# An attention block and a mixture of experts on one core: the causal mask of the first score pass moved from TensorE to one fused VectorE operation per head and query tile

## The chip, the cores and the metric

The kernel runs on 1 core of one Trainium2 chip. The metric is the device time of one execution, in microseconds (us). A core has five engines with a queue of instructions each: PE (TensorE, matrix multiplication), DVE (VectorE), ACT (ScalarE), POOL (GpSimd) and SP (SyncE, which here only issues DMAs). They meet by semaphores. Matmul results land in PSUM, eight banks of 512 float32 columns on 128 partitions; everything else lies in SBUF.

## The reference

```
x: (2, 512, 256), 16 heads of 16
scores = q @ k.T * 0.25
scores = where(triu(k=1), -inf, scores)
attn   = softmax(scores)
x = x + layernorm(attn_block(layernorm(x)))
x = x + layernorm(moe(layernorm(x)))       # shared expert + best of 8 experts, sigmoid gate
```

The softmax is computed with the true maximum of each row, so the kernel needs, for each query and head, the largest score that the causal mask leaves.

## The kernel before

Two batches of 512 rows are worked in eight groups (GROUPS = 8) of four heads, four groups a batch. Each group goes through two passes over its scores.

**First pass** (the maxima). m_scores on PE (L1264) writes scores with the query on the partitions: for head j and query tile qt (128 queries) the scores against the keys 0 to w = 128 (qt + 1). Only keys up to the tile's own diagonal block are computed, so the mask matters in the last 128 of the w columns alone. m_plan (L335) packs the 16 pairs of head and query tile into 11 banks, M_BANKS:

```
return [([0], 3), ([1], 3), ([2], 3), ([3], 3), ([0], 2), ([1], 2), ([2], 2), ([3], 2),
        ([0, 2], 1), ([1, 3], 1), ([0, 2, 1, 3], 0)]
```

Banks 0 to 3 thus hold one head of 512 columns, 4 to 7 one head of 384, 8 and 9 two heads of 256, bank 10 four heads of 128. The matmuls leave their sum open, and one more matmul, of the identity ident_b and the bf16 tile mask (0 or -1e30, L1279 and L1280), adds the mask to the diagonal block of every head in the bank and raises m_filled. On DVE, maxima (L867) takes one tensor_reduce with max per bank (L876) into rmax, one column per head and query tile, and raises m_reduced. There are two PSUM banks for this pass, m_ps[0] and m_ps[1], so bank n is filled only when bank n - 2 is reduced (L1273).

max_transpose (L1282) waits for all 11 banks of the group, transposes rmax, and ACT (L632) and DVE (L882, max_lo) split the negated maxima in two parts; SP copies them as two further rows into q_op, so that the second pass gets scores from which the maximum is already taken.

**Second pass.** st_scores (L1288) computes the transposed scores in five units of two banks each, ACT exponentiates a unit (L619), POOL zeroes what the mask forbids (L519), pv on PE (L1309) multiplies with v, ACT copies out (L626), o_transposes (L1322, L1328) turns it back and DVE normalises (L892, L895).

The order on every engine is written out by hand. Groups 0 to 2 (LAG = 3) run their first pass inside the preparation: between their banks PE, ACT and DVE make the operands q_op and k_op of the other heads (L1372 on PE, L652 on ACT, L967 on DVE). From step s = 3 on, step s does the first pass of group s and the second pass of group s - 3. One step on PE (L1380 to L1425): st unit 0; banks 0, 1; pv 1 and 3 of the group before; max_transpose of step s - 1; bank 2; st 1; pv 2; banks 3, 4; st 2; pv 0; banks 5, 6; st 3; bank 7; o_transposes; bank 8; st 4; banks 9, 10. On DVE (L974): banks 0 to 2; max_lo; banks 3 to 8; normalise; banks 9, 10.

POOL makes the constants before (L478 to L504), among them ident_b, mask, k_rows and k_ones. Helpers mm (L1175) and the split products all have line L1176 in the profile, so its matmuls are told apart by their tiles: ps<-q_op,k_even and ps<-q_op,k_odd are the second pass, and ps<-k_even,q_op and ps<-k_odd,q_op the first.

Of the kernel before, what the change touches and what calls it, by code (L numbers as in the profile page):

```python
# [16 lines left out]
ALU = mybir.AluOpType  # L17
ACT = mybir.ActivationFunctionType
AX = mybir.AxisListType
F32 = mybir.dt.float32  # L20
F32R = mybir.dt.float32r
BF16 = mybir.dt.bfloat16
# [3 lines left out]
P = 128  # L26
NEG = -1e30
# [33 lines left out]
def build_block(nc, x, Wqkv, bqkv, Wout, bout, router_w, w_gate_up, w_down, shared_gate_up, shared_down, out):  # L61
    NB, S, D = x.shape
# [13 lines left out]
    with ctx:  # L76
        def sem(name):
            return ctx.enter_context(nc.semaphore(name))
# [5 lines left out]
        def at(name, shape, dt, offset):  # L84
# [13 lines left out]
        q_op = [at(f"q_op{b}", [P, 8, S], F32R, (32 + 32 * b) * KB) for b in range(NB)]  # L98

        k_op = [[at(f"k_even{b}", [P, 8, S], F32R, (48 + 32 * b) * KB),  # L100
                 at(f"k_odd{b}", [P, 8, S], F32R, (188, 16)[b] * KB)] for b in range(NB)]
# [42 lines left out]
        def little(name, shape, dt, size):  # L144
            t = at(name, shape, dt, small[0])
            n = size
            for k in shape[1:]:
                n *= k
            small[0] += (n + 31) // 32 * 32
            return t  # L150

        ident = little("ident", [P, P], F32, 4)
        ident_b = little("ident_b", [P, P], BF16, 2)
        mask = little("mask", [P, P], BF16, 2)
        mT_hi = little("mT_hi", [16, P], F32R, 4)
        mT_lo = little("mT_lo", [16, P], F32R, 4)
        bqk = little("bqk", [P, 4], F32, 4)
# [9 lines left out]
        rmax = little("rmax", [P, 2, 16], F32, 4)  # L167
# [33 lines left out]
        m_ps = [ps[:, 4 + i, :] for i in range(2)]  # L201
# [28 lines left out]
        m_filled = sem("m_filled")  # L230
        m_reduced = sem("m_reduced")
# [133 lines left out]
        MT_ORDER = [2 * (j % 2) + j // 2 for j in range(4)]  # L365
# [82 lines left out]
        def _(pool):  # L448
            steps = 0

            def step(ins):
                nonlocal steps
                steps += 1
                ins.then_inc(pool_step, 1)
# [7 lines left out]
                                    base=0, pattern=[[-1, P]], channel_multiplier=1))  # L462
# [14 lines left out]
                      allow_small_or_imprecise_dtypes=True).then_inc(consts_ready, 1)  # L477
            step(pool.memset(sel[:, :, :, :].bitcast(F32), 0.0))  # L478
            step(pool.memset(mask[:, :], 0.0))
            step(pool.memset(ident_b[:, :], 0.0))  # L480
            step(pool.memset(k_rows[:, :], 1.0))
            step(pool.memset(v_sb[:, :, :, 16:32], 1.0))
            pool.wait_ge(pool_step, steps)
# [2 lines left out]
            for m, part in ((0, 0), (0, 2), (1, 1), (2, 0), (2, 1), (3, 2)):  # L486
                view = sel_v[:, m, :, 16 * part:16 * part + 16]
                step(pool.affine_select(out=view, in_=view.bitcast(F32), compare_op=ALU.not_equal, fill=1.0,
                                        base=0, pattern=[[-16, 8], [-1, 16]], channel_multiplier=1))
            step(pool.affine_select(out=ident_b[:, :], in_=ident_b[:, :], compare_op=ALU.not_equal, fill=1.0,  # L490
                                    base=0, pattern=[[-1, P]], channel_multiplier=1))
            step(pool.affine_select(out=mask[:, :], in_=mask[:, :], compare_op=ALU.is_ge, fill=NEG,
                                    base=0, pattern=[[-1, P]], channel_multiplier=1))
            step(pool.affine_select(out=k_rows[:, 0:1], in_=k_rows[:, 0:1], compare_op=ALU.is_ge, fill=0.0,
                                    base=63, pattern=[[0, 1]], channel_multiplier=-1))
            step(pool.affine_select(out=k_rows[:, 1:2], in_=k_rows[:, 1:2], compare_op=ALU.is_ge, fill=0.0,
                                    base=-64, pattern=[[0, 1]], channel_multiplier=1))

            for r in (48, 49):
                pool.wait_ge(pool_step, steps)  # L500
                step(pool.affine_select(out=k_ones[:, :], in_=k_ones[:, :], compare_op=ALU.not_equal, fill=1.0,
                                        base=-r, pattern=[[-64, 2]], channel_multiplier=1))
# [19 lines left out]
            for s in range(LAG, GROUPS + LAG):  # L522
                for u in range(5):
                    causal(s - LAG, u)

                    if (s, u) in ((GROUPS + 1, 1), (GROUPS + 2, 0)):
# [12 lines left out]
                               pattern=[[1, P]], channel_multiplier=-1).then_inc(rconsts_ready, 1)  # L539
# [235 lines left out]
        def _(dve):  # L775
# [91 lines left out]
            def maxima(g, banks):  # L867
                for i in banks:
                    heads, qt = m_plan()[i]
                    n = M_BANKS * g + i  # L870
                    w = P * (qt + 1)
                    dve.wait_ge(m_filled, n + 1)
                    if g >= 2:
                        dve.wait_ge(mT_filled, g - 1)
                    c = 4 * MT_ORDER[heads[0]] + qt
                    dve.tensor_reduce(rmax[:, g % 2, c:c + 4 * (len(heads) - 1) + 1:4],  # L876
                                      m_ps[n % 2][:, 0:w * len(heads)].rearrange("p (h c) -> p h c", c=w),
                                      AX.X, ALU.max).then_inc(m_reduced, 1)

            def max_lo(g):  # L880
                dve.wait_ge(mT_act, g + 1)
# [292 lines left out]
        def _(pe):  # L1174
            def mm(o, lhsT, rhs, start, stop):  # L1175
                return pe.matmul(o, lhsT, rhs, start=start, stop=stop)  # L1176
# [87 lines left out]
            def m_scores(g, banks):  # L1264

                b, gi = divmod(g, NG)
                if banks[0] == 0:
                    prepared(f"SK{b}{2 * gi + 1}")
                for i in banks:
                    heads, qt = m_plan()[i]  # L1270
                    n = M_BANKS * g + i
                    if n >= 2:
                        pe.wait_ge(m_reduced, n - 1)  # L1273
                    w = P * (qt + 1)
                    for k, j in enumerate(heads):
                        pair = 2 * gi + j // 2
                        mm(m_ps[n % 2][:, w * k:w * k + w], q_op[b][:, pair, qt * P:qt * P + P],
                           k_op[b][j % 2][:, pair, 0:w], k == 0, False)
                    diagonal = m_ps[n % 2][:, 0:w * len(heads)].rearrange("p (h c) -> p h c", c=w)[:, :, w - P:w]  # L1279
                    mm(diagonal, ident_b[:, :], mask[:, :].unsqueeze(1).to_broadcast([P, len(heads), P]), False, True).then_inc(m_filled, 1)  # L1280

            def max_transpose(g):  # L1282
                pe.wait_ge(m_reduced, M_BANKS * (g + 1))
# [273 lines left out]
```

## Time and profile before

| what | value |
|---|---|
| median of 3 runs | 303.11 us (302.74 to 303.68) |
| the profiled execution: its span, first to last instruction | 301.9 us |
| its own time beside the span | not given; 1.2 us lie between the span and the median |
| PE, DVE, ACT, POOL busy | 256.9, 205.8, 159.8, 105.3 us |
| mean granted TensorE clock | 0.956 of full speed |

The profile is of one execution. A row of the timeline gives the start from the span's first instruction, the duration, and in brackets how long the engine sat idle and who released it; "x2" merges neighbours of one kind. Durations of one engine overlap: the next instruction may start before the one before has ended, so the cost of one among others is read from start to start. Matmul ends are modelled, and a PE that is always busy is not a PE at its peak.

### The profile page before, as it was taken

To read this page: it belongs to the slowest core of one execution; us is meant where nothing else is said; L and a number is where in the kernel's file an instruction comes from. 1 tells how busy PE (TensorE), PEld (TensorE's weight loads), DVE (VectorE), ACT (ScalarE), POOL (GpSimd) and SP (SyncE) were. 2 spreads that over 40 slices of the span, in tenths; PEclk is the share of its full clock that TensorE was granted. 3 is DMA by queue.
4 is the path that set the end of the run, shared out by engine and by line. 5 is a ranking of instruction groups with operands and counts; after the bars stand their busy time and mean duration, and the time that the engine had idled before them with its cause. 6 is when DMAs were issued, how large, how long until landed. Compare 5 with 4: busy or idle time off the path is not lost.

```text
span 301.9 us, 4628 instructions
## 1 busy us (share of the span) xinstructions
PE 256.9 (85%) x1545; PEld 196.1 (65%) x1545; DVE 205.8 (68%) x421; ACT 159.8 (53%) x236; POOL 105.3 (35%) x157
## 2 busy tenths in 40 slices
PE   0669899987999999998889799945879999999940
PEld 0559667654665665674678697844758888888830
DVE  2885766786666775568657828633649999999840
ACT  1313488877565565778461554461645757475400
POOL 1920000001322232335411100724626767676762
PEclk9959999999999999999799989995999999999996
DMA  7899991000744728000196300456213323232100
GB/s 244 185 83 134 134 259 44 4 3 1 257 143 167 279 48 323 3 2 0 12 350 198 115 25 2 171 108 211 103 53 92 109 70 117 66 104 70 53 25 0
DMA packets 20095, 32.97 MB, mean 109 GB/s; under 512 B 1880, under 2 KB 12904, under 8 KB 20072
## 3 DMA queue, kind: packets, MB, share of 16 engines
q1 hardware_dynamic: 17104, 27.28, 34.2%
q0 software_dynamic: 1744, 4.20, 4.5%
q10 hardware_dynamic: 1224, 1.19, 1.2%
q8 instruction: 13, 0.21, 0.3%
q14 instruction: 10, 0.08, 0.1%
HBM read 22.43 MB, written 11.02 MB: 111 GB/s over the span
## 4 chain that ended last, share of the span: by engine, by line
PE 54%; DVE 18%; POOL 9%; DMA 6%; issue 6%; ACT 5%; DVEq 0%; ACTq 0%; POOLq 0%
PE ps L1176 45%; PE ps L1318 5%; POOL rstd L473 4%; POOL xs_dram L547 2%; DVE row_sb L802 2%; DMA xs_dram<-row_sb,pos_u 2%; DVE wsl_lo L1143 2%; DMA row_sb<-L_attn_x 2%; DMA ysh_dram<-ysh_sb,pos_u 1%; DVE stats L792 1%; PE ps L1328 1%; DVE h_sb L1106 1%; PE ps L1345 1%; POOL out L565 1%; ACT pT L619 1%
## 5 line engine op out<-in xcount | busy, mean ns | idle before, releaser
L876 DVE TENSOR_REDUCE rmax<-ps 128x1 f32<-128x512 f32 (+3 forms) x88 | 54.1, 638 | 20.5 <-PE ps L1176 18.5
L519 POOL TENSOR_SCALAR_AFFINE_SELECT pT<-pT 128x512 f32<-128x512 f32 (+1 forms) x40 | 22.0, 552 | 104.5 <-ACT pT L619 104.5
L619 ACT ACTIVATE pT<-ps 128x1024 f32<-128x1024 f32 x40 | 40.7, 1026 | 26.5 <-PE ps L1176 26.5
L1143 DVE TENSOR_TENSOR wsl_lo<-wgu_sb,wsl_hi 128x1024 fp32r<-128x1024 f32 x30 | 37.9, 1270 | 2.6 <-ACT wsl_hi L742 2.6
L473 POOL TENSOR_TENSOR rstd<-var_e,mhalf 128x1 f32<-128x1 f32 (+1 forms) x21 | 26.7, 1271 | 34.6 <-DVE var_e L798 26.6
L646 ACT ACTIVATE silu_sb<-ps 128x512 f32<-128x512 f32 x23 | 13.7, 597 | 43.3 <-PE ps L1176 43.3
L1176 PE MATMUL ps<-wsl_hi,xinT_hi 128*128 128x512 f32 x60 | 28.0, 467 | 4.1 <-DVE xinT_lo L1136 3.2
L742 ACT ACTIVATE wsl_hi<-wgu_sb 128x1024 fp32r x30 | 30.3, 1065 | 1.5 <-issue 1.5
L1176 PE MATMUL ps<-wdn_sb,rhT 128*128 x120 | 28.4, 380 | 0.9 <-ACT rhT L646 0.9
L1176 PEld LDWEIGHTS ps<-wdn_sb,rhT 128*128 128x128 f32 x120 | 22.6, 189 | 4.7 <-issue 1.2
L1318 PE MATMUL ps<-pT,v_sb 128*32 128x512 f32 (+3 forms) x256 | 22.0, 441 | 2.7 <-POOL pT L519 2.3
L1176 PE MATMUL ps<-wsl_hi,xinT_lo 128*128 128x512 f32 x60 | 24.1, 402 | 0.0
L1176 PE MATMUL ps<-wsl_lo,xinT_hi 128*128 128x512 f32 x60 | 23.9, 398 | 0.0
L1176 PE MATMUL ps<-q_op,k_even 128*128 128x128 f32 (+2 forms) x64 | 22.2, 393 | 1.4 <-issue 1.1
L1176 PE MATMUL ps<-mask,ident_b 128*128 128x128 bf16 (+2 forms) x88 | 22.4, 254 | 0.0
L1176 PE MATMUL ps<-k_even,q_op 128*128 128x512 f32 (+3 forms) x64 | 20.6, 363 | 1.6 <-DVE rmax L876 1.6
L565 POOL DMA_INDIRECT out<-ysl,dest_u x15 | 17.6, 1175 | 12.2 <-POOL ysl L563 12.2
L1176 PE MATMUL ps<-k_odd,q_op 128*128 128x512 f32 (+3 forms) x64 | 19.7, 349 | 0.5 <-DVE rmax L876 0.5
L1176 PE MATMUL ps<-q_op,k_odd 128*128 128x128 f32 (+2 forms) x64 | 18.3, 331 | 0.0
L1176 PEld LDWEIGHTS ps<-k_odd,q_op 128*128 128x128 f32 x64 | 11.1, 188 | 8.7 <-DVE rmax L876 6.9
L1176 PEld LDWEIGHTS ps<-wsl_hi,xinT_hi 128*128 128x128 f32 x60 | 11.7, 195 | 7.0 <-issue 2.7
L1176 PEld LDWEIGHTS ps<-mask,ident_b 128*128 128x128 bf16 x88 | 8.4, 96 | 11.0 <-issue 6.6
(174 smaller groups left out, 610.7 us busy)
## 6 DMA issues: line engine op xcount, KB each, us to landing
wgu_sb<-L_ffn_w_gate_up SPq DMA_DIRECT2D x8, 1024.0 KB, 6.1
wdn_sb<-L_ffn_w_down SPq DMA_DIRECT2D x8, 512.0 KB, 7.7
xs_dram<-zero_sb SPq DMA_DIRECT2D x1, 3847.5 KB, 33.8
xin<-xs_dram SPq DMA_DIRECT2D x15, 256.5 KB, 2.8
ysh_dram<-zero_sb SPq DMA_DIRECT2D x1, 1920.0 KB, 38.2
ysh_in<-ysh_dram SPq DMA_DIRECT2D x15, 128.0 KB, 2.2
row_sb<-L_attn_x SPq DMA_DIRECT2D x2, 512.0 KB, 6.4
sgu_raw<-L_ffn_shared_gate_up SPq DMA_DIRECT2D x1, 1024.0 KB, 5.0
```

Source lines behind the costliest of these rows:

```text
L473: pool.tensor_tensor(rstd[:, tiles], var_e[:, tiles], mhalf[:, tiles], ALU.pow).then_inc(rstd_ready, 1)
L519: pool.affine_select(out=view, in_=view, compare_op=ALU.is_ge, fill=0.0, base=0, pattern=pattern, channel_multiplier=-1).then_inc(causal_d ...
L547: pool.indirect_dma_start(xs_dram, bass.IndirectOffsetOnAxis(pos_u[:, t:t + 1], 0), row_sb[:, t, :], None).then_inc(scattered, 16)
L565: pool.indirect_dma_start(out_rows, bass.IndirectOffsetOnAxis(dest_u[:, s:s + 1], 0), ysl[:, s % 4, :], None, bounds_check=NT * P - 1, oob ...
L619: act.activation(pT[:, u, :], st_ps[n % 2].rearrange("p i c -> p (i c)"), ACT.Exp, scale=SCALE) \
L646: return act.activation(out_ap, in_ap, func).then_inc(post_act, 1)
L742: act.activation(wsl_hi[s % 2][:, :, F * half:F * half + F], owned_half(e, half), ACT.Copy) \
L802: return dve.tensor_scalar(dst[:, t, :], src[:, t, :], mv[:, t, 0:1], rstd[:, t:t + 1], ALU.subtract, ALU.mult)
L876: dve.tensor_reduce(rmax[:, g % 2, c:c + 4 * (len(heads) - 1) + 1:4], m_ps[n % 2][:, 0:w * len(heads)].rearrange("p (h c) -> p h c", c=w), ...
L1143: dve.tensor_tensor(wsl_lo[s % 2][:, :, cols], owned_half(e, half), wsl_hi[s % 2][:, :, cols].bitcast(F32), ALU.subtract).then_inc(wsl_lo_ ...
L1176: return pe.matmul(o, lhsT, rhs, start=start, stop=stop)
L1318: last = pe.matmul(o_ps[32 * j:32 * j + 32, kt * P:S], v_sb[:, TB * b + kt, 4 * gi + j, :], pT[:, u, c:c + w], start=kt == 0, stop=kt == 2 ...
```

## The change

- The identity ident_b and the matmul that adds the mask are gone. The last score matmul of a bank closes the sum and raises m_filled.
- The mask tile is 512 wide in place of 128: zeros, with the diagonal block in its last 128 columns. A score block of w columns takes the mask's last w.
- In place of one tensor_reduce per bank, DVE runs one tensor_tensor_reduce per head and query tile: it adds the mask to the scores, writes the masked scores back where they were in PSUM, and writes their maximum (started from -1e30) into one column of rmax. A group has 16 of them where it had 11 reductions. The last of a bank raises m_reduced.

```diff
         ident = little("ident", [P, P], F32, 4)
-        ident_b = little("ident_b", [P, P], BF16, 2)
-        mask = little("mask", [P, P], BF16, 2)
+        mask = little("mask", [P, S], BF16, 2)
...
             step(pool.memset(mask[:, :], 0.0))
-            step(pool.memset(ident_b[:, :], 0.0))
...
-            step(pool.affine_select(out=ident_b[:, :], in_=ident_b[:, :], compare_op=ALU.not_equal, fill=1.0,
-                                    base=0, pattern=[[-1, P]], channel_multiplier=1))
-            step(pool.affine_select(out=mask[:, :], in_=mask[:, :], compare_op=ALU.is_ge, fill=NEG,
+            step(pool.affine_select(out=mask[:, S - P:S], in_=mask[:, S - P:S], compare_op=ALU.is_ge, fill=NEG,
                                     base=0, pattern=[[-1, P]], channel_multiplier=1))
...
                     c = 4 * MT_ORDER[heads[0]] + qt
-                    dve.tensor_reduce(rmax[:, g % 2, c:c + 4 * (len(heads) - 1) + 1:4],
-                                      m_ps[n % 2][:, 0:w * len(heads)].rearrange("p (h c) -> p h c", c=w),
-                                      AX.X, ALU.max).then_inc(m_reduced, 1)
+                    for k, j in enumerate(heads):
+                        c = 4 * MT_ORDER[j] + qt
+                        scores = m_ps[n % 2][:, w * k:w * k + w]
+                        last = dve.tensor_tensor_reduce(scores, scores, mask[:, S - w:S], 1.0, NEG, ALU.add, ALU.max,
+                                                        rmax[:, g % 2, c:c + 1])
+                    last.then_inc(m_reduced, 1)
...
                     for k, j in enumerate(heads):
                         pair = 2 * gi + j // 2
-                        mm(m_ps[n % 2][:, w * k:w * k + w], q_op[b][:, pair, qt * P:qt * P + P],
-                           k_op[b][j % 2][:, pair, 0:w], k == 0, False)
-                    diagonal = m_ps[n % 2][:, 0:w * len(heads)].rearrange("p (h c) -> p h c", c=w)[:, :, w - P:w]
-                    mm(diagonal, ident_b[:, :], mask[:, :].unsqueeze(1).to_broadcast([P, len(heads), P]), False, True).then_inc(m_filled, 1)
+                        last = mm(m_ps[n % 2][:, w * k:w * k + w], q_op[b][:, pair, qt * P:qt * P + P],
+                           k_op[b][j % 2][:, pair, 0:w], k == 0, k == len(heads) - 1)
+                    last.then_inc(m_filled, 1)
```

## Rows read from the trace of the kernel before

**Rows 1.** The page: busy shares, and two of its costliest groups.

```profile
PE 256.9 (85%) x1545; PEld 196.1 (65%) x1545; DVE 205.8 (68%) x421; ACT 159.8 (53%) x236; POOL 105.3 (35%) x157
...
L876 DVE TENSOR_REDUCE rmax<-ps 128x1 f32<-128x512 f32 (+3 forms) x88 | 54.1, 638 | 20.5 <-PE ps L1176 18.5
...
L1176 PE MATMUL ps<-mask,ident_b 128*128 128x128 bf16 (+2 forms) x88 | 22.4, 254 | 0.0
```

**Rows 2.** Windows: stretch, its length, busy time of each engine, clock, DMA.

```profile
36.00:73.00 37.00, 33.74 (x171) 22.74 (x171) 27.14 (x47) 29.66 (x47) 0.42 (x1) 1.00 0.28 67
...
99.00:109.60 10.60, 10.60 (x82) 6.45 (x81) 7.35 (x15) 5.86 (x8) 2.73 (x5) 1.00 0.49 194
```

**Rows 3.** Timeline of DVE, group 6: banks 3 and 4; 5 and 6; 8 to 10.

```profile
105.70 1.16 DVE L876 TENSOR_REDUCE rmax<-ps 128x1 f32<-128x512 f32 x2 [0.70 <-PE ps L1176]
108.07 1.02 DVE L876 TENSOR_REDUCE rmax<-ps 128x1 f32<-128x384 f32 x2 [1.21 <-PE ps L1176]
...
110.05 0.69 DVE L876 TENSOR_REDUCE rmax<-ps 128x2 f32<-128x512 f32 x1 [0.25 <-PE ps L1176]
110.65 0.25 DVE L892 RECIPROCAL orec<-ps 128x16 f32<-128x16 f32 x1
...
111.28 2.10 DVE L876 TENSOR_REDUCE rmax<-ps 128x2 f32<-128x512 f32 x3
```

**Rows 4.** Timeline of PE, same group: banks 7 and 8, then bank 1 of the next.

```profile
108.80 0.33 PE L1176 MATMUL ps<-k_odd,q_op 128*128 128x384 f32 x1
108.97 0.23 PE L1176 MATMUL ps<-mask,ident_b 128*128 128x128 bf16 x1
109.04 0.60 PE L1328 MATMUL ps<-ident,oT_sb 128*128 128x128 f32 x4
109.40 0.48 PE L1176 MATMUL ps<-k_even,q_op 128*128 128x256 f32 x2
109.72 0.28 PE L1176 MATMUL ps<-mask,ident_b 128*128 128x256 bf16 x1
...
112.61 0.51 PE L1176 MATMUL ps<-k_odd,q_op 128*128 128x512 f32 x1
112.95 0.23 PE L1176 MATMUL ps<-mask,ident_b 128*128 128x128 bf16 x1
113.11 0.53 PE L1318 MATMUL ps<-pT,v_sb 128*32 128x384 f32 x4
```

**Rows 5.** The chain that ended last, from bank 8 of group 6 on.

```profile
109.64 3.54 PE ps L1176 x21
```

**Rows 6.** Timeline of PE, banks 3 and 4: a score matmul between two masks.

```profile
105.47 0.42 PE L1176 MATMUL ps<-k_even,q_op 128*128 128x384 f32 x1
105.74 0.23 PE L1176 MATMUL ps<-mask,ident_b 128*128 128x128 bf16 x1
```

**Rows 7.** Groups of DVE by form: busy, mean ns of one, idle before.

```profile
L1106 DVE TENSOR_TENSOR h_sb<-ps,silu_sb 128x512 f32<-128x512 f32 x15 | 10.3, 684 | 2.4 <-PE ps L1176 2.3
...
L1124 DVE TENSOR_SCALAR var_e<-mv 128x1 f32<-128x1 f32 x15 | 2.3, 154 | 0.5
```

**Rows 8.** Timeline of DVE: four small operations in a row.

```profile
6.98 0.38 DVE L795 BATCH_NORM_AGGREGATE mv<-stats 128x2 f32<-128x6 f32 x4
```

**Rows 9.** Timeline of PE: the last group's transpose of the maxima.

```profile
123.70 0.28 PE L1286 MATMUL ps<-ident,rmax 128*16 128x128 f32 x1
```

**Rows 10.** The chain that ended last, in the preparation stage.

```profile
62.67 0.68 DVE rmax L876
...
69.43 1.15 issue
```

**Rows 11.** Timeline of ACT: the last copy of the preparation.

```profile
69.69 0.79 ACT L580 ACTIVATE k_even<-ps,k_ones,k_rows 128x512 fp32r<-128x512 f32 x1
```

**Rows 12.** Instructions of the tile k_rows: ns min/median/max, first and last start.

```profile
L580 ACT ACTIVATE k_even<-ps,k_ones,k_rows x16: 756/771/792, 30.7 to 69.7; 128x512 fp32r<-128x512 f32 x16
...
L496 POOL TENSOR_SCALAR_AFFINE_SELECT k_rows<-k_rows x1: 194/194/194, 15.3 to 15.3; 128x1 f32<-128x1 f32 x1
```

More of the change, by code:

```diff
@@ L874, in maxima @@
                         dve.wait_ge(mT_filled, g - 1)
-                    c = 4 * MT_ORDER[heads[0]] + qt
-                    dve.tensor_reduce(rmax[:, g % 2, c:c + 4 * (len(heads) - 1) + 1:4],
-                                      m_ps[n % 2][:, 0:w * len(heads)].rearrange("p (h c) -> p h c", c=w),
-                                      AX.X, ALU.max).then_inc(m_reduced, 1)
+                    for k, j in enumerate(heads):
[4 more added lines that the diff above has]
+                    last.then_inc(m_reduced, 1)
             def max_lo(g):
```

## The prediction

> **What bounds the kernel now.** I read the page first, for the busy shares and the costliest groups: TensorE (PE) is busy 85% of the span and VectorE (DVE) 68% [rows 1]. The reductions of the first score pass are DVE's largest group, 88 for 54.1 us, and the 88 mask matmuls that the change removes are 22.4 us of PE busy time. That 22.4 us is not the prize, since matmuls overlap. The windows come next, to cut the pass into stages [rows 2]: a preparation stage from 36 to 73 us (groups 0 to 2 of eight), where PE, ACT and DVE are busy 33.7, 29.7 and 27.1 of 37 us, and from 78 to 120.3 us a regular stage whose groups take 10.6 us, PE full by its busy time, DVE 7.4. A reader would stop there and call the regular stage bound by PE. The timeline of one group shows otherwise at one place.
>
> **Where PE is bound and where DVE is.** In the order of the program, DVE takes bank 8 (two heads), the normalisation of the group before (two operations), bank 9 (two heads), bank 10 (four heads), then banks 0 and 1 of the next group. PE has only two score banks, so its fill of bank 1 waits for the reduction of bank 10. In the rows, DVE runs without a gap from 110.05 (bank 8) through 110.65 and 110.93 to the three reductions from 111.28 [rows 3], the second of which, bank 10, ends at 111.28 + 0.60 + 0.69 = 112.57; PE starts bank 1 at 112.61 [rows 4]. So this stretch, 2.56 us in each group, belongs to DVE, although the chain of waits books all of it to PE, as 3.54 us of L1176 [rows 5]. Outside it DVE idles before its reductions (0.70, 1.21, 0.25 us before banks 3, 5 and 8 [rows 3]) and PE sets the pace.
>
> **What the change takes from PE.** A mask of one head costs more than its own start. From a 384-column matmul right behind a mask to the next start is 0.27 us (105.47 to 105.74 [rows 6]), and from one behind another score matmul 0.17 us (108.80 to 108.97 [rows 4]); with the mask's own 0.03 that is 0.13 us. Outside DVE's stretch a group has seven masks, those of banks 1 to 7. Banks 3 and 5 are followed by a wide score matmul and give 0.13 each, bank 2 about the same, 0.12. Banks 4 and 6 are followed by 128-column matmuls, which take 0.11 anyway, and give about 0.07 each. Banks 1 and 7 are followed by matmuls with other tiles, which start 0.16 and 0.07 behind the mask [rows 4]; I take 0.07 each. Sum: 2 x 0.13 + 0.12 + 4 x 0.07 = 0.66 us a group. The masks of banks 9, 10 and 0 lie inside DVE's stretch and free nothing. The exception is bank 8's: without it DVE can begin when the last score matmul ends, at 109.88, and not when the mask does, at 110.00 [rows 4], so the stretch starts 0.13 earlier.
>
> **What it adds to DVE.** The columns stay as they are, 5120 a group, but 11 reductions become 16 operations, each with an accumulator to write out. Start to start, a reduction of 512 columns behind another takes 1.16 - 0.55 = 0.61 us and one of 384 takes 1.02 - 0.55 = 0.47 [rows 3]: 0.14 us per 128 columns and some 0.07 fixed. By that line 256 columns take 0.34 and 128 take 0.20. That a second input from SBUF costs nothing of itself is what the rows say: a tensor_tensor of 512 columns from PSUM and SBUF takes 684 ns, the reduction of as many 0.69 us [rows 3, 7]. Unknown is the price X of the running maximum and its write. From below: nothing. From above: one whole operation on a 128x1 tile, 0.154 us [rows 7]. Four small operations in a row take 0.38 us where one takes 0.15, so one more costs 0.077 [rows 7, 8]; the read of an accumulator must besides come behind its own operation, and could lose some of the overlap of neighbours (0.69 busy against 0.61 start to start, 0.08 [rows 3]). I take X = 0.10 us, between 0.077 and 0.154 and nearer to the first. The operation also writes its 128 x w result back into PSUM, for which the trace has no row of DVE; I price that at nothing and hold a rival for it.
>
> The Trainium skill speaks against the change here. VectorE: DVE Perf Modes, in its section on two Vector instructions with no wait between them, counts an operation that also writes out its accumulator as two instructions, and its rules for kernel authors say to minimise the operation count. The Vector Engine (DVE) Microarchitecture Reference (measured stream behaviour) gives some 75 ns for each instruction; the 0.07 fixed of [rows 3] agrees. By the two together X would be 0.075, which is the rival "no change" below.
>
> **The DVE stretch, new.** Bank 8: 2 x 0.34 + 2X. Normalisation: 0.63, unchanged. Bank 9: 0.68 + 2X. Bank 10: 4 x 0.20 + 4X, with rounding 0.83 + 4X, and 0.08 to its visible end, 0.05 to PE. In all 2.95 + 8X against 2.56: +0.39 + 8X, less the earlier start 0.13, +0.26 + 8X. At X = 0.10 it is +1.06 us.
>
> **The sum over the regular stage.** Groups 3 to 7 have five PE-paced parts: 5 x -0.66 = -3.30. Four stretches between groups: 4 x (0.26 + 8X). The last stretch ends in the transpose of the maxima, which stands at 123.70 with some 0.47 us of slack to bank 10's end [rows 9]: -0.21 + 8X. Together -2.5 + 40X, +1.5 us at X = 0.10. Bank 8's mask is counted in the stretch alone.
>
> **The preparation stage.** 33 masks at some 0.12 would be 4 us if PE set the pace. It does so only in parts: the chain passes through DVE's queue, as at 62.67, and its 1.15 us of "issue" at 69.43 is PE waiting for ACT's last copy, which ends at 69.69 + 0.79 = 70.48 [rows 10, 11]; ACT is busy 80% of the stage [rows 2]. PE running ahead there only waits longer. I allow 0.6 us saved, in group 0, and against it I count five reductions on the chain that each grow by X: -0.6 + 5X.
>
> Sum: -3.1 + 45X, from -3.1 us at X = 0 through zero at 0.069 to +3.8 at 0.154. At X = 0.10 it is **+1.4 us**, half a per cent. POOL loses two operations on ident_b and gets a mask four times as wide; its other constants are made by 15.5 us and ACT's k_even first reads them at 30.7 [rows 12], so nothing. If that cover went, it would be under 0.5 us. Nothing is moved past a queue: maxima keep their place in DVE's order, and the instructions behind them (mT_lo, normalisation) wait longer by what stands above.
>
> The trace's span is 301.9 us, 1.2 under the median of 303.1, which is time around the span and is left alone. The forecast is 303.1 + 1.4 = 304.5. A difference under 0.3% (0.9 us) can't be told from none here.
>
> **Rivals.** (1) No change: X is the 0.077 of one more small operation. -3.1 + 3.5 = +0.4, 303.5 us. For it: the spacing of the small operations. Against: those don't depend on each other. (2) Faster, the other side: the maximum comes out with the stream and its write hides in the overlap, X below 0.049. What decides is the stretch from bank 8 to bank 1: if it grows by less than the 0.66 us that PE wins outside, the whole gains. At X = 0.02, -2.2, 300.9 us. For it: bank 8's reduction gives two results and is followed after 0.60 us, bank 3's gives one and is followed after 0.61 [rows 3], so a result as such costs nothing. Against: there they leave by the ordinary write path, which here is taken by the 512-column result. (3) Much slower: reading and writing one PSUM bank at once halves the rate. 5.3 us more per group make DVE the bound, 10.7 + 16 x 0.17 + 0.9 = 14.3 us of work against 10.6: +3.7 x 5 in the regular stage and some +12 in the preparation, about 334 us. For it only that the trace has no such write. (4) X near or over 0.154, because a custom operation starts slower than a built-in one: +3.8 and more, 307 us and up. (5) The change doesn't do what it says: the operation is run as an add and a separate maximum; that is case 3 in its time.
>
> **Chances.** X over 0.089 gives slower: forecast 0.30, case 4 0.16, cases 3 and 5 together 0.06, sum 0.52. X between 0.049 and 0.089: 0.27. Below: 0.21. The range runs from X = 0.01 (-2.6) to X near 0.2 (+5.9): 300.5 to 309.0, leaving out case 3 and the ends of 2 and 4.
>
> **What would show it.** In the new profile: the matmuls from mask gone; 128 operations on rmax in place of 88, and their start-to-start time at 512 columns, 0.71 us if X = 0.10 (0.61 in rival 2, over 1.1 in rival 3); the stretch from bank 8 to PE's bank 1 at 3.75 us; groups of 11.0 us where they took 10.6, with PE waiting for rmax at banks 10 and 1; the preparation stage shorter by under 0.5. The operations on rmax busy for some 70 us in place of 54. I am wrong if the stretch stays under 3.2 us, if the groups shrink, or if the preparation stage moves by more than 1.5 us, which would say that it was bound elsewhere than I read.

## The result, and the profile after

The changed kernel takes 302.07 us (median of 20 runs, 299.31 to 305.37) against 303.53 us of the kernel before (20 runs, 301.49 to 304.52): ratio 0.993, interval 0.9903 to 0.9958. The ratio leaves out the runs that were over 1.5% above the fastest of their kernel, six of the changed kernel's and none of the other's, and the medians leave out nothing, so it gives 2.1 us and they 1.5. The change is faster, by well under 2%; 304.5 us was forecast, and slower was held likeliest. The profiled execution took 301.26 us with a span of 299.2 us, 2.1 under the time. (For the kernel before, 1.2 us lay between the span of one execution and the median of others; a later profile of it, with its own time, has 1.8: 304.38 and 302.6.) Two later comparisons of the same two kernels gave 0.9888 [0.9853, 0.9922] and 0.9966 [0.9931, 1.0001], so the gain lies between 0.3 and 1.1%, and the last interval just reaches none; the changed kernel's own runs spread over 6 us, twice as wide as those of the kernel before.

First the page of the changed kernel: the busy shares, and the two groups that stand in place of [rows 1].

```profile
PE 250.5 (84%) x1457; PEld 193.5 (65%) x1457; DVE 214.4 (72%) x589; ACT 159.6 (53%) x236; POOL 104.2 (35%) x155
...
L874 DVE CUSTOM_DVE_ANT_0 ps<-ps,mask 128x512 f32<-128x512 f32 (+3 forms) x128 | 60.2, 515 | 12.8 <-PE ps L1174 12.2
...
L874 DVE DVE_READ_ACCUMULATOR2_ANT rmax<- 128x1 f32 x128 | 17.9, 140 | 0.0
```

PE has lost exactly its 88 mask matmuls (1545 to 1457). DVE has 168 more instructions: 128 fused operations and 128 accumulator reads for 88 reductions. The busy sum, 60.2 + 17.9 = 78.1 us against 54.1, looks like 24 us of new work. Most of it is not, as the timeline of DVE shows for the stretch of [rows 3] (bank 8, normalisation, bank 9, bank 10, then bank 0):

```profile
109.02 0.43 DVE L874 CUSTOM_DVE_ANT_0 ps<-ps,mask 128x256 f32<-128x256 f32 x1
109.37 0.14 DVE L874 DVE_READ_ACCUMULATOR2_ANT rmax<- 128x1 f32 x1
109.37 0.47 DVE L874 CUSTOM_DVE_ANT_0 ps<-ps,mask 128x256 f32<-128x256 f32 x1
109.75 0.14 DVE L874 DVE_READ_ACCUMULATOR2_ANT rmax<- 128x1 f32 x1
109.75 0.25 DVE L890 RECIPROCAL orec<-ps 128x16 f32<-128x16 f32 x1
...
111.10 0.33 DVE L874 CUSTOM_DVE_ANT_0 ps<-ps,mask 128x128 f32<-128x128 f32 x1
111.35 0.14 DVE L874 DVE_READ_ACCUMULATOR2_ANT rmax<- 128x1 f32 x1
111.35 0.33 DVE L874 CUSTOM_DVE_ANT_0 ps<-ps,mask 128x128 f32<-128x128 f32 x1
...
111.85 0.33 DVE L874 CUSTOM_DVE_ANT_0 ps<-ps,mask 128x128 f32<-128x128 f32 x1
112.10 0.14 DVE L874 DVE_READ_ACCUMULATOR2_ANT rmax<- 128x1 f32 x1
112.10 0.73 DVE L874 CUSTOM_DVE_ANT_0 ps<-ps,mask 128x512 f32<-128x512 f32 x1
```

A read starts in the same hundredth as the operation behind it. So its 0.14 us is not time in the queue; what counts is the step from one fused operation to the next, 0.35 or 0.38 us at 256 columns and 0.25 at 128. The price X of the prediction has to be read from there.

The timeline of PE through the same stretch, against [rows 4]:

```profile
109.30 0.40 PE L1174 MATMUL ps<-k_odd,q_op 128*128 128x256 f32 x2
109.95 0.44 PE L1174 MATMUL ps<-k_even,q_op 128*128 128x128 f32 x2 [0.25 <-DVE rmax L874]
...
111.39 0.47 PE L1174 MATMUL ps<-k_even,q_op 128*128 128x512 f32 x1 [0.26 <-DVE rmax L874]
112.29 0.50 PE L1174 MATMUL ps<-k_odd,q_op 128*128 128x512 f32 x1 [0.43 <-DVE rmax L874]
```

PE now shows waits for rmax before banks 10, 0 and 1. From DVE's start of bank 8 to PE's start of bank 1 it is 112.29 - 109.02 = 3.27 us, where it was 2.56. The windows of the changed kernel, of the two stretches of [rows 2]:

```profile
99.00:109.60 10.60, 9.65 (x70) 5.86 (x69) 8.38 (x36) 5.80 (x8) 2.67 (x5) 1.00 0.45 180
36.00:73.00 37.00, 32.05 (x139) 23.02 (x138) 31.09 (x114) 29.58 (x48) 0.42 (x1) 0.97 0.24 64
```

In the regular stage PE is busy 9.65 of 10.6 us, no longer full; DVE rose from 7.4 to 8.4. And yet a group, from one transpose of the maxima to the next, takes 10.68 us, against 10.62: the regular stage has gained nothing. The chain that ended last shows why: it passes through DVE where it had one long piece of PE [rows 5].

```profile
110.38 0.42 DVE ps L874
...
112.10 0.15 DVE rmax L874
```

The gain is in the preparation. I mark four points in each profile: the first score matmul, the transpose of the maxima of group 2 (end of the preparation), that of group 7 (end of the pass), and the end of the span. Here are two profiles of each kernel, the second ones from runs told below:

```
                        preparation   groups 3 to 7               pass    behind it
before                  36.31         10.48 10.61 10.62 10.62 9.58   88.23   178.2
before, once more       36.31         10.48 10.61 10.61 10.63 9.58   88.23   180.0
changed                 34.69         11.48 10.68 10.68 10.68 9.25   87.46   176.2
changed, third time     34.72         10.76 10.67 10.69 10.68 9.24   86.76   175.9
```

The preparation is 1.6 us shorter, and that is all of the gain within the pass. These four rows also differ behind the pass, by 2 us or more, where the change edits nothing; more on this below. (The 11.48 in the first row of the changed kernel comes with a drop of the clock, which the first run below takes up.)

### The profile page after: what moved, and what is told of

The parts are those of the page before. It is cut to its first block, busy times and chain, and to the rows that moved or that the text cites. A ratio compares the mean times of both kernels' runs of the same rounds, so it can differ in the third digit from the quotient of the medians.

```text
span 299.2 us, 4617 instructions
## 1 busy us (share of the span) xinstructions
PE 250.5 (84%) x1457; PEld 193.5 (65%) x1457; DVE 214.4 (72%) x589; ACT 159.6 (53%) x236; POOL 104.2 (35%) x155
## 4 chain that ended last, share of the span: by engine, by line
PE 58%; DVE 19%; POOL 7%; issue 7%; DMA 4%; ACT 4%; DVEq 0%; ACTq 0%; POOLq 0%
PE ps L1174 47%; PE ps L1315 5%; DVE ps L874 4%; POOL xs_dram L543 2%; DVE row_sb L798 2%; POOL rstd L472 2%; DMA xs_dram<-row_sb,pos_u 2%; PE ps L1342 2%; DMA row_sb<-L_attn_x 2%; DVE rmax L874 2%; PE ps L1508 1%; DVE stats L788 1%; PE ps L1325 1%; POOL out L561 1%; PE ps L1492 1%
## 5 line engine op out<-in xcount | busy, mean ns | idle before, releaser
L874 DVE CUSTOM_DVE_ANT_0 ps<-ps,mask 128x512 f32<-128x512 f32 (+3 forms) x128 | 60.2, 515 | 12.8 <-PE ps L1174 12.2
L472 POOL TENSOR_TENSOR rstd<-var_e,mhalf 128x1 f32<-128x1 f32 (+1 forms) x21 | 25.7, 1225 | 32.8 <-DVE var_e L794 27.0
L1174 PE MATMUL ps<-k_odd,q_op 128*128 128x512 f32 (+3 forms) x64 | 20.7, 365 | 2.9 <-DVE rmax L874 2.8
L1174 PE MATMUL ps<-q_op,k_even 128*128 128x128 f32 (+2 forms) x64 | 20.1, 360 | 1.8 <-issue 1.6
L1174 PEld LDWEIGHTS ps<-k_even,q_op 128*128 128x128 f32 x64 | 11.3, 192 | 10.9 <-DVE rmax L874 8.2
L874 DVE DVE_READ_ACCUMULATOR2_ANT rmax<- 128x1 f32 x128 | 17.9, 140 | 0.0
L1174 PEld LDWEIGHTS ps<-q_op,k_even 128*128 128x128 f32 x64 | 12.2, 200 | 6.0 <-issue 4.6
```

The costliest lines, as they stand in the source:

```text
L472: pool.tensor_tensor(rstd[:, tiles], var_e[:, tiles], mhalf[:, tiles], ALU.pow).then_inc(rstd_ready, 1)
L874: last = dve.tensor_tensor_reduce(scores, scores, mask[:, S - w:S], 1.0, NEG, ALU.add, ALU.max, rmax[:, g % 2, c:c + 1])
```

## The experiments

The numbers below are those of the table: lengths between these points, and the step of a regular group. The letters in the quoted expectations are those of my theories: A holds that the stretch from bank 8 to bank 1 is DVE's and the rest of a regular group PE's; B that the gain comes from a stage behind the pass; F that PE's new waits let its clock drop. The others are named by what they claim of a run.

**The changed kernel once more**, unedited.

> The changed kernel, a second time. In its first profile the first score pass (up to the last group's transpose of the maxima) ended 0.73 us earlier than before (122.97 against 123.70), and the whole span was 2.7 us shorter. Theory A (the pass alone was changed, the other 2 us are the landing time of one DMA, which took 4.45 us before and some 2 us in that profile): the transpose stands at 122.5 to 123.5 again, groups take 10.7 us, and what lies behind it differs from run to run with the landing of ysh_dram. Rival B (the late stage gained by the change): the late stage is shorter again by 2 us, with the DMA landing early.

Ratio 0.9888 [0.9853, 0.9922] (299.56 us, 7 runs). But its profile, of an execution of 305.04 us, shows a pass of 89.13 us, longer than before's, and the last transpose at 125.2 us, outside the 122.5 to 123.5 expected. The windows of its groups 3 to 6 tell why:

```profile
70.80:82.40 11.60, 10.32 (x58) 6.24 (x56) 9.33 (x37) 6.04 (x7) 3.14 (x6) 0.85 0.49 175
82.40:93.80 11.40, 10.45 (x75) 6.08 (x71) 8.46 (x35) 5.88 (x7) 2.72 (x5) 0.94 0.55 196
93.80:105.30 11.50, 10.55 (x71) 6.19 (x70) 8.45 (x35) 5.88 (x7) 2.72 (x5) 0.91 0.49 184
105.30:116.00 10.70, 9.76 (x74) 5.88 (x71) 8.46 (x35) 5.88 (x7) 2.72 (x5) 1.00 0.28 104
```

The granted clock is 0.85, 0.94 and 0.91 in three groups of 11.3 to 11.6 us, and 1.00 in the fourth, of 10.67. The records show two pieces of 3.4 us, at 71.9 and 92.4 us, in which the lower of the two levels (1.2 GHz) was granted (half-clock pieces from here on); the second straddles two groups. The first profile of the changed kernel has one, at 70.6. Neither profile of the kernel before has any within the pass. As to the landing of ysh_dram that theory A names: DVE waits for it 4.0 and 3.9 us in the two profiles of the kernel before, 1.8 us in the first of the changed kernel and not at all in this one and the third.

**The mask alone away.** The kernel before, less PE's mask matmul, with the plain reduction kept. It leaves the causal mask out of the first score pass.

```diff
-                           k_op[b][j % 2][:, pair, 0:w], k == 0, False)
-                    diagonal = m_ps[n % 2][:, 0:w * len(heads)].rearrange("p (h c) -> p h c", c=w)[:, :, w - P:w]
-                    mm(diagonal, ident_b[:, :], mask[:, :].unsqueeze(1).to_broadcast([P, len(heads), P]), False, True).then_inc(m_filled, 1)
+                           k_op[b][j % 2][:, pair, 0:w], k == 0, k == len(heads) - 1)
+                    last.then_inc(m_filled, 1)
```

> This kernel leaves the causal mask out of the first pass altogether: one plain reduction per bank, no mask matmul, so the maxima are taken over the whole computed width. It has PE's part of the change alone. Theory A (what PE gives up is worth 0.65 us a group outside VectorE's stretch, and the stretch from bank 8 to bank 1 is VectorE's): groups of 9.9 to 10.0 us against 10.6 before, the stretch 2.56 us as before, the pass shorter by 3.2 (groups) + 1.4 (preparation) = some 4.5 us, about 299 us. Rival C (the stretch was paced by PE as well): it shortens by the two or three masks in it, 0.3 to 0.5 us, and groups take 9.5.

0.9802 [0.9765, 0.984]. Group 9.90 us (-0.72), preparation 33.71 (-2.60), pass 82.19 (-6.04). The stretch is 2.57 us (104.59 to 107.16), as A has it. The mask matmuls are worth 6 us and not 22.4. A holds for the regular stage; but the preparation gives 2.6, where I had allowed 0.6 in the prediction and 1.4 here.

**Both masks.** PE's mask kept, and DVE's fused operations beside it; the cut shows it against the kernel before. The mask is added twice.

```diff
+                        last = dve.tensor_tensor_reduce(scores, scores, mask[:, S - w:S], 1.0, NEG, ALU.add, ALU.max,
+                                                        rmax[:, g % 2, c:c + 1])
...
-                    mm(diagonal, ident_b[:, :], mask[:, :].unsqueeze(1).to_broadcast([P, len(heads), P]), False, True).then_inc(m_filled, 1)
+                    mm(diagonal, ident_b[:, :], mask[:, S - P:S].unsqueeze(1).to_broadcast([P, len(heads), P]), False, True).then_inc(m_filled, 1)
```

> The masks stay on PE and VectorE runs the fused operation as well (the mask is added twice, which changes no maximum). It has VectorE's part of the change alone. Theory A: the stretch from bank 8 to bank 1 grows from 2.56 to 3.3 us and nothing else in a group moves, so groups take 11.3 us against 10.6; preparation up to 1 us longer; about 307 us. Rival D (the fused operation was never on a path that matters): groups of 10.6, 303.5.

1.0155 [1.0112, 1.0198]. Group 11.38 (+0.77), preparation 37.15 (+0.84), pass 92.44 (+4.21). The stretch is 3.27 us (112.63 to 115.90), that of the changed kernel to a hundredth. The two halves add up to the change: -0.72 + 0.77 = +0.05 in a group, where the change gives +0.06; -2.60 + 0.84 = -1.8 in the preparation, where it gives -1.6.

**The operation count alone** (split). The kernel before, with one plain reduction per head and query tile.

```diff
+                    for k, j in enumerate(heads):
+                        c = 4 * MT_ORDER[j] + qt
+                        last = dve.tensor_reduce(rmax[:, g % 2, c:c + 1], m_ps[n % 2][:, w * k:w * k + w], AX.X, ALU.max)
+                    last.then_inc(m_reduced, 1)
```

> The kernel before, with one plain reduction per head and query tile in place of one per bank: 16 reductions a group, masks on PE as before. It has the price of the number of operations without the price X of the fused one. Theory A: the stretch from bank 8 to bank 1 grows by 5 x 0.07 = 0.37 us, groups of 11.0 us against 10.6, total 305. Set beside the kernel with both masks and fused operations (11.38) the rest, 0.3 to 0.4, is 8X, X = 0.04. Rival H (the price sits in the fused operation, the number costs nothing): groups of 10.6 to 10.7, and X = 0.09.

1.002 [0.9995, 1.0046]. Group 10.93 (+0.31), preparation 36.49 (+0.18), pass 89.69 (+1.46). Its timelines of DVE and PE give the stretch with plain reductions:

```profile
110.90 0.76 DVE L877 TENSOR_REDUCE rmax<-ps 128x1 f32<-128x256 f32 x2 [0.25 <-PE ps L1176]
```

```profile
113.78 0.49 PE L1176 MATMUL ps<-k_odd,q_op 128*128 128x512 f32 x1 [0.16 <-DVE rmax L877]
```

It is 113.78 - 110.90 = 2.88 us (2.95 in the prediction). With fused operations, in the changed kernel, it is 3.27: over eight operations (3.27 - 2.88) / 8 = 0.05 us. That is X, as an average: the price of the accumulator and of the write to PSUM together, which no run here parts. The kernel with both masks, less this one, says the same by the group: (11.38 - 10.93) / 8 = 0.06.

**The change only where it doesn't raise the count** (hybrid): fused operations for the banks of one head, PE's mask and one reduction for banks 8 to 10.

```diff
+                    if len(heads) == 1:
...
+                            last = dve.tensor_tensor_reduce(scores, scores, mask[:, S - w:S], 1.0, NEG, ALU.add, ALU.max,
+                                                            rmax[:, g % 2, c:c + 1])
+                        last.then_inc(m_reduced, 1)
+                    else:
...
+                        dve.tensor_reduce(rmax[:, g % 2, c:c + 4 * (len(heads) - 1) + 1:4],
...
```

> The fused operation for the eight banks of one head, the matmul mask and the one reduction for the three banks of two and four heads (8, 9, 10). Theory A: the stretch from bank 8 to bank 1 goes back to 2.6 us and the 0.65 us outside it stay gained: groups of 10.0 us, preparation as in the changed kernel or shorter, the transpose of the maxima at some 119.8, about 299 us, faster than both. Rival E (the price sits in each fused operation, not in the number of heads in a bank): groups of 10.4 or more.

0.9855 [0.9824, 0.9887], 298.3 us. Group 10.10 (-0.52), preparation 34.89, pass 84.87 (-3.36). Its timeline of DVE through the stretch, which takes 2.57 us (107.67 to PE's bank 1 at 110.24):

```profile
107.67 0.69 DVE L884 TENSOR_REDUCE rmax<-ps 128x2 f32<-128x512 f32 x1 [0.17 <-PE ps L1184]
108.28 0.25 DVE L900 RECIPROCAL orec<-ps 128x16 f32<-128x16 f32 x1
108.56 0.42 DVE L903 TENSOR_TENSOR row_sb<-ps,orec 128x256 f32<-128x256 f32 x1
108.91 1.28 DVE L884 TENSOR_REDUCE rmax<-ps 128x2 f32<-128x512 f32 x2
110.24 0.70 DVE L879 CUSTOM_DVE_ANT_0 ps<-ps,mask 128x512 f32<-128x512 f32 x1
```

From the start of bank 9 to the start of the next bank 0 it is 110.24 - 108.91 = 1.33 us, where the changed kernel needs 112.10 - 110.38 = 1.72. So the one-head masks are worth taking away and those of the three shared banks are not.

**The other half** (multi): fused operations for banks 8 to 10 only. Against the hybrid, on DVE and on PE:

```diff
-                    if len(heads) == 1:
+                    if len(heads) > 1:
```

> The mirror of the hybrid: the fused operation on the banks of two and four heads (8, 9, 10) alone, masks on PE and plain reductions for the one-head banks. Theory A: the two halves add up. The hybrid takes 10.10 us a group, 0.51 less than before, and the whole change 10.68, 0.07 more, so this takes 0.58 more than before: 11.2 us, total 305 to 306. Rival: the halves don't add, 10.8 or less.

1.0045 [1.0014, 1.0077]. Group 11.20 (+0.59), preparation 36.03 (-0.28), pass 90.12 (+1.89). The halves add up again: -0.52 + 0.59 = +0.07 in a group, against +0.06. In the preparation -1.42 and -0.28 make -1.7, against -1.6.

**The hybrid with fused operations everywhere in groups 0 to 2.** Against the hybrid, again on both engines:

```diff
-                    if len(heads) == 1:
+                    if len(heads) == 1 or g < LAG:
```

> As the kernel with the fused operation on one-head banks alone, but in groups 0 to 2 (the preparation) all banks take it, so that PE has no mask there at all. Theory A: in the preparation PE, ACT and VectorE take turns, so three masks a group are worth at most 0.1 us each: the first transposed score matmul comes 0 to 0.5 us earlier after the first score matmul than in the hybrid (33.9 us), groups 10.1 us, total within 0.5 us of it. Rival: the fused operations on banks 8 to 10 delay VectorE's copies there and it is 0.5 us or more slower.

0.9944 [0.992, 0.9968]. Preparation 34.69, 0.2 shorter than the hybrid's, but a group 3 of 11.25 us with a half-clock piece at 70.9, so a pass of 85.38, 0.5 over the hybrid's. Its time, 300.4 us, is 2 us over the hybrid's, where 0.5 was expected; the two were not run side by side, and the pass explains 0.5 of it. The preparation's gain lies almost wholly in the masks of the one-head banks.

**PE's waits filled.** The changed kernel, with the score matmuls of banks 9 and 0 issued twice in the regular groups; each second time writes over the first.

```diff
-                    for k, j in enumerate(heads):
+                    for k, j in [*enumerate(heads)] * (2 if i in (9, 0) and LAG <= g else 1):
```

> The changed kernel, in which PE computes the scores of banks 9 and 0 twice in groups 3 to 7, so that it works where it waited for VectorE; the second pass over a bank overwrites the first and the results are the same. Theory F (PE's waits of 0.4 to 0.7 us in the stretch from bank 8 to bank 1 let its granted clock drop to 1.2 GHz in some executions, for 3.4 us at a time, which costs 0.6 to 0.9 us each and spreads the runs of the changed kernel over 298.6 to 305.4 us): groups stay at 10.7 us, no half-clock window lies between 70 and 123 us, and the runs lie within 2 us of each other near 300. Rival G (the spread comes from the late stage, from DMA landings): the runs spread as those of the changed kernel do.

0.9949 [0.9921, 0.9977], group 10.68, pass 87.08, no half-clock piece in it. Its waits are shorter and not gone, 0.26 and 0.20 us before banks 0 and 1. None of its 12 runs is above 301.7 us; of the changed kernel's 39 runs, 15 are above 303. But the two were not run side by side: the kernel before had a median of 301.97 beside the filled kernel, and of 302.57 to 303.53 beside the changed one. Its own runs spread over 4.0 us, where theory F had 2 and the kernel before beside it shows 3.1. So F gets some support from the missing slow tail, and no proof.

And F has a rival that my runs don't test. PE waits once more, for ACT at the end of the preparation, and three of the four half-clock pieces within a pass stand right behind that wait, as here, in the hybrid with fused operations in groups 0 to 2:

```profile
69.49 0.47 PE L1184 MATMUL ps<-q_op,k_even 128*128 128x512 f32 x1 [1.55 <-issue]
```

The wait ends at 69.49 us and the piece begins at 70.9, before this kernel's first stretch from bank 8 to bank 1; and from 82 to 112 us the profile lists no wait of PE for rmax at all. In the first two profiles of the changed kernel the wait ends at 69.2 and 69.8, and the pieces begin at 70.6 and 71.9. Eight of the fourteen profiles have this wait at 1.54 to 1.61 us, and three of them have such a piece; six have it at 1.13 to 1.15 us, the kernel before and the hybrid among them, and none has one. That is too few to show a cause. The fourth piece, at 92.4 us, stands amid the regular groups. Why a given execution drops and another of the same kernel doesn't stays open.

**Before once more, and the changed kernel a third time**, unedited.

> The kernel before, profiled a second time, to part the pass from what lies behind it. In the first profile the pass (first score matmul of the pass to the last transpose of the maxima) took 88.2 us and what lies behind it 178.2; in nine profiles of other variants the latter took 175.1 to 179.5, in no order of what was changed. Theory A: the pass takes 88.2 us within 0.3 again, and the rest anything from 175 to 180. Rival B (the change shortens the late stage): the rest takes 178 or more again.

> The changed kernel, a third profile and more runs. Theory A: groups of 10.68 us, and a pass of 86.8 us plus 0.6 to 0.9 us for each half-clock window in it; the timed runs from 298.5 to 305.5, those above 303 with a mean clock of 0.95 or less, as in 10 of 27 so far. The rest behind the pass 175 to 180 us.

The kernel before repeats its pass to a hundredth (88.23), but takes 180.0 us behind it where it took 178.2; that fits rival B (178 or more) and stands at the end of theory A's range. The changed kernel took 0.9966 [0.9931, 1.0001]; its profile, 297.2 us long, is the only one of the three of this kernel without a half-clock piece in the pass. Four of its 12 runs are above 303, all four with a mean clock of 0.945 or less, as expected. A window of its group 4:

```profile
80.05:90.70 10.65, 9.71 (x73) 5.84 (x69) 8.46 (x35) 5.89 (x7) 2.73 (x5) 1.00 0.59 223
```

The pass, 86.76 us, is 1.47 under before's. What lies behind the pass takes 174.0 to 180.0 us in fourteen profiles, with the same code there but for one wait of PE in the last two kernels below: 178.0 with no mask, 179.5 with both, 177.6 and 175.3 for split and multi, 176.2, 177.7 and 175.9 for the changed kernel. I see no order of the edits in it. What does vary is the time at the lower clock and the landing of ysh_dram: the longest, 180.0 us, has 17.1 us at the lower clock before the last stage (up to 280 us) and 3.9 us of wait for the landing, the shortest, 174.0, has 6.8 us and no wait. Still, both profiles of the kernel before are longer there than all three of the changed kernel, so rival B isn't refuted.

**The order of DVE's queue.** In the changed kernel the maxima of banks 9 and 10 are moved ahead of the normalisation, so that PE's bank 1 doesn't wait for it; PE then waits for o_normed before it uses that PSUM again.

```diff
+                if s < GROUPS:
+                    maxima(s, range(9, M_BANKS))
                 if 0 <= s - LAG - 1 < GROUPS:
                     normalise(s - LAG - 1)
-                if s < GROUPS:
-                    maxima(s, range(9, M_BANKS))
...
+                    pe.wait_ge(o_normed, NG)
```

> The changed kernel, with VectorE's normalisation moved from between banks 8 and 9 to behind bank 10 (PE takes one more wait, so that the output projection still comes behind it). Theory A (the stretch from bank 8 to PE's fill of bank 1 is VectorE's queue): the stretch loses the 0.63 us of the normalisation, 3.27 to 2.64 us, groups go from 10.68 to 10.0 to 10.1, 4 x 0.6 = 2.5 us in the pass, about 298. Rival C (PE paces the stretch): groups stay at 10.6 or more.

0.9867 [0.9826, 0.9909], 299.85 us. Group 10.19 (-0.49 against the changed kernel, where 0.6 was expected), preparation 34.72 as there, pass 85.46. Its timelines of DVE and PE:

```profile
106.66 0.43 DVE L874 CUSTOM_DVE_ANT_0 ps<-ps,mask 128x256 f32<-128x256 f32 x1
...
109.25 0.14 DVE L874 DVE_READ_ACCUMULATOR2_ANT rmax<- 128x1 f32 x1
109.25 0.25 DVE L890 RECIPROCAL orec<-ps 128x16 f32<-128x16 f32 x1
```

```profile
108.61 0.39 PE L1174 MATMUL ps<-k_even,q_op 128*128 128x512 f32 x1
109.44 0.49 PE L1174 MATMUL ps<-k_odd,q_op 128*128 128x512 f32 x1 [0.44 <-DVE rmax L874]
```

The stretch is 109.44 - 106.66 = 2.78 us in place of 3.27: the two operations taken out of it were worth 0.49, and the group shrank by 0.49. So the stretch is on the path, and the order of DVE's queue sets its length. (0.14 of the 0.63 us expected didn't come: it is 2.78 and not 2.64.)

**Both remedies**: the hybrid with that order.

> The hybrid (fused operation on one-head banks, matmul masks on the rest) with the normalisation behind bank 10. Theory A: the stretch would be 2.56 - 0.63 = 1.9 us by VectorE, but PE's own work in it is some 2.3 us with the masks of banks 9 and 10, so PE becomes the bound: groups of 9.7 to 9.8 us against 10.10, pass 1.3 us shorter than the hybrid's 84.9, about 297. Rival: groups of 9.5, or unchanged at 10.1.

0.9871 [0.9829, 0.9912], 298.91 us. Group 9.97, where I had expected 9.7 to 9.8; pass 84.53. The stretch is 2.43 us (107.55 to 109.98), yet PE has hardly a gap left in it (0.09 us before bank 1), so in this kernel PE sets the pace inside the stretch as well. The three best, 0.9855, 0.9867 and 0.9871, can't be told apart by their times; by the medians alone they are 0.986, 0.989 and 0.986 of the kernel before.

## Why the prediction was wrong

**The sum.** It was -3.1 + 45X with X = 0.10, +1.4 us; the pass of the changed kernel with the full clock throughout shows -1.47. The 2.9 us between them are in three terms.

**X, the failed step: -2.25 us.** "I take X = 0.10 us, between 0.077 and 0.154": it is 0.05 by the stretches of split and changed kernel, 0.05 by 128-column steps (0.25 against the 0.20 of the line from [rows 3], which split confirms), 0.01 and 0.04 by 256-column ones (0.35 and 0.38 against 0.34), 0.01 to 0.05 at 384 (0.48 to 0.52 from an operation to its read, against steps of 0.47). 45 x 0.05 in place of 45 x 0.10 is -2.25. The lower bound, one more small operation, was no lower bound: in the timeline the read starts with the next operation and overlaps it. The row that should have weighed more was the one I gave to rival 2, the reduction with two results that costs no more than one with a single result [rows 3]. By the form, in the groups of DVE, the fused operation with its write to PSUM is busy hardly longer than the plain reduction:

```profile
L874 DVE CUSTOM_DVE_ANT_0 ps<-ps,mask 128x512 f32<-128x512 f32 x32 | 22.4, 704 | 7.1 <-PE ps L1174 7.0
```

704 ns against 687 for the reduction of 512 columns in the kernel before, and 26 to 44 ns more at 384, 256 and 128 columns (577, 451 and 326 against 551, 419 and 282 in split). The write was rightly priced near nothing, and rivals 3, 4 and 5 are gone. Of the Trainium skill's two rules that I set against the change (VectorE: DVE Perf Modes, on two Vector instructions with no wait between them; Vector Engine (DVE) Microarchitecture Reference, on measured stream behaviour), the first is borne out in its form, for the trace has a second instruction for each operation; the second, some 75 ns for each, doesn't hold for this one, whose pair costs 10 to 50 ns more than the reduction.

**The preparation: -1.24 us.** Worked with X = 0.05, "-0.6 + 5X" is -0.35; measured -1.59. The masks give 2.6 us there, and the fused operations take 0.84. The failed sentence is "PE running ahead there only waits longer". It rested on the last copy of ACT alone. In the changed kernel the chain has

```profile
64.24 3.42 PE ps L1174 x18
67.66 1.55 issue
69.21 0.95 PE ps L1174 x3
```

The wait for ACT did grow, from 1.15 to 1.55 us, as I said. But ACT's last copy itself comes sooner: it starts at 68.3 us in place of 69.7 (tile k_even), because ACT had been waiting for PE earlier on. Counted from the first score matmul, ACT's operations come 0.25 us sooner from its second one on, 0.7 by the 16th, 1.2 by the 28th and 1.42 at its last copy; most of these steps stand at its waits for PE. The waits of ACT in the preparation (36 to 73 us of the kernel before, 36 to 71 after) have

```profile
ACT k_odd L604 <- PE ps L1176: 1.2, 6, 0.2
```

in the kernel before, and

```profile
ACT k_odd L600 <- PE ps L1174: 0.7, 3, 0.3
```

in the changed one. These waits on k_odd are a part of it only. ACT, busy 80%, was no bound: it handed PE's delay on. The kernel without masks shows the same from the other side, 2.6 us shorter with ACT's and DVE's work as it was.

**Groups 3 to 7: +0.62 us.** With X = 0.05, -2.5 + 40X is -0.5; measured +0.12 over groups 3 to 7 (0.28 + 0.06 + 0.07 + 0.06 - 0.34 by the steps of the third profile, with rounding). The stretch was right: 2.95 + 8X = 3.35, measured 3.27. The PE-paced rest was some 0.14 a group too rich: from PE's bank 1 to DVE's bank 8 it was 8.06 us and is 7.41, -0.65, where 0.66 and the earlier start of 0.13 had promised -0.79. That a group gives back in the stretch (+0.71) what it wins outside (-0.65) is why taking the masks from PE brings nothing here. Nearly half of the 0.62 is group 3 alone, which grew by 0.28: the sum took it for a group like the others, but directly behind the preparation PE waits for DVE more often. The waits of PE in group 3 have

```profile
PE ps L1176 <- DVE rmax L876: 0.3, 1, 0.3
```

in the kernel before, and in the third profile of the changed kernel

```profile
PE ps L1174 <- DVE rmax L874: 1.4, 4, 0.5
```

**Signs.** The waits of PE for rmax came where they were said, the stretch stayed above 3.2 (3.27, where 3.75 was forecast), the regular groups did not shrink (10.68, where 11.0 was forecast). At 512 columns the step is 0.62 to 0.65 us, and 0.71 was forecast. The preparation moved by 1.6 us, past the 1.5 that was to show that it was read wrongly. The rivals: "no change" and "faster" were to be told apart by X alone; 0.05 lies on their border, and the preparation decided it.

**Left open.** The pass accounts for -1.5 us only in the profile without a drop of the clock; in the other two it is 0.8 us shorter and 0.9 us longer than before's. When the clock drops within the pass, it costs 0.6 to 0.9 us for each group that it touches, about half of the gain. The medians of the three comparisons give 1.5, 3.0 and 1.4 us. So the pass alone hardly carries the whole gain, and some of it may lie behind the pass. The spans of the timed runs say the same: with a mean clock of 0.964 to 0.967 they are 296.5 to 297.7 us in eight runs of the changed kernel and 300.2 to 301.4 in six of the kernel before, their medians 3.5 us apart. With what lies behind the pass varying by 6 us from profile to profile, such a part is neither shown nor excluded, and no run here gives a cause for it.

## What to carry to other kernels

Split a busy engine's time into stretches by what ends last, and price each edit in each stretch: the same change was worth -1.6 us in the preparation, -0.65 in a group outside the stretch, and cost 0.71 within. An engine that is busy 80% and whose last piece ends the stage is not yet its bound: look whether its earlier pieces wait for the engine that you relieve. Where a change wins in one place and loses in another, make it only where it wins (the hybrid took 3.4 us off the pass where the whole change took 1.5), or move what needn't stand in the stretch out of it.

## What the runs showed of the hardware

- A fused operation with an accumulator shows as two instructions, the second (140 ns on 128x1) starting with the next operation. From the start of the operation to that of its read it took 0.25, 0.34 to 0.38 and 0.48 to 0.52 us at 128, 256 and 384 columns, against steps of 0.20, 0.33 and 0.47 for plain reductions. Busy time overstates it: 24 us more, for an estimated 128 x 0.05 = 6.4 us in the queue and 40 more operations at 0.07 fixed, 2.8 us.
- DVE reading and writing the same PSUM bank was nearly as fast as reading alone: 704 ns against 687 at 512 columns, 326 against 282 at 128.
- 88 short mask matmuls with 22.4 us of PE busy time were worth 6.0 us of the pass when they were taken out.
- PE was at the lower clock level for 3.4 us at a time within the pass in two of the three profiles of the changed kernel and in one of the nine of edited kernels; in neither of the kernel before. Three of these four pieces began 1.4 to 2.1 us behind the end of PE's wait of 1.5 us at the end of the preparation, the fourth amid groups with waits of 0.25 to 0.43 us before three banks. That either wait causes it is not shown.
